# Weights of 176 sparse tiles fetched by GpSimd gathers, and one packed register word per dense tile on TensorE

## The edit

The weights of the 176 tiles no longer come from VectorE. VectorE brings each sparse tile's window number to all partitions, computes for each of its edges the place of its weight in the DRAM table of inverse counts, and GpSimd gathers the values, 128 of four bytes for each tile, ahead of its gathers of round 0. VectorE waits for them before round 1. The three words of a dense tile become one: the count in the low seven bits, the PSUM column in bit AW (1024), the place to open in bits AW and NOWHERE (2048). TensorE's sequencer takes them apart with ANDs and loads eight words at a time.

```diff
@@ constants
-    FEW = 4
+    FEW = 8
@@ tiles in SBUF
+        early = [b * NT // FB + i for b in range(FB) for i in range(WINS)]
+        inv_dram_col = inv_dram.rearrange("a (d o) -> (a d) o", o=1)
+        weight_at = e_i[:, 0:NT]
@@ GpSimd, ahead of round 0
+            pool.wait_ge(s_sparse, 1)
+            pool.wait_ge(s_inv_w, 16)
+            for t in early:
+                pool.indirect_dma_start(
+                    out=weight[:, t:t + 1], out_offset=None, in_=inv_dram_col,
+                    in_offset=bass.IndirectOffsetOnAxis(ap=weight_at[:, t:t + 1], axis=0)
+                ).then_inc(s_looked, 16)
+            pool.wait_ge(s_looked, 16 * len(early))
             gather(0, h0_table, g_src)
@@ TensorE, window numbers of the tiles
-                pe.matmul(banks[6 + half][0:1, 0:WB], order_col[:, :],
+                pe.matmul(banks[6 + half][:, 0:WB], order_col[:, :].to_broadcast([NW, P]),
                           win_ge[:, half * WB:(half + 1) * WB], start=True, stop=True)
@@ TensorE, build_counts
                     if k == 0:
-                        few = slice(3 * (t % TURNS), 3 * (t % TURNS + min(FEW, DT - t)))
                         _, turn = nc.values_load_multi_w_load_instructions(
-                            turns[t // TURNS][0:1, few], engines=[mybir.EngineType.PE],
-                            min_val=0, max_val=NOWHERE,
+                            turns[0:1, t:min(DT, t + FEW)], engines=[mybir.EngineType.PE],
+                            min_val=0, max_val=NOWHERE + AW + P - 1,
...
-                    after, at, opened = turn[3 * k:3 * k + 3]
+                    at = nc.s_assert_within(
+                        turn[k] & AW, 0, AW,
...
+                    opened = nc.s_assert_within(
+                        turn[k] & (NOWHERE + AW), 0, NOWHERE + AW,
...
                     if t:
-                        pe.wait_ge(s_free, after & 127)
+                        pe.wait_ge(s_free, turn[k] & (P - 1))
@@ VectorE, words for TensorE
+                dve.tensor_copy(weight[:, half * WB:(half + 1) * WB],
+                                banks[6 + half][:, 0:WB])
...
-            done(dve.tensor_copy(after_of, after_i))
             done(dve.tensor_scalar(set_of, after_i, 1, None, ALU.bitwise_and))
-            done(dve.tensor_scalar(set_of, set_of, float(-AW), float(AW), ALU.mult, ALU.add))
-            done(dve.scalar_tensor_tensor(open_of, set_of, float(-NOWHERE), is_new, ALU.add,
-                                          ALU.mult))
-            done(dve.tensor_scalar(open_of, open_of, float(NOWHERE), None, ALU.add))
-            done(dve.tensor_copy(turns[0], turns_i[:, 0:3 * TURNS]))
-            dve.tensor_copy(turns[1][:, 0:3 * (DT - TURNS)], turns_i[:, 3 * TURNS:3 * DT]
-                            ).then_inc(s_win, 1)
+            done(dve.tensor_scalar(set_of, set_of, float(-AW), float(AW + NOWHERE),
+                                   ALU.mult, ALU.add))
+            done(dve.scalar_tensor_tensor(set_of, is_new, float(-NOWHERE), set_of, ALU.mult,
+                                          ALU.add))
+            dve.tensor_tensor(turns, after_i, set_of, ALU.add).then_inc(s_win, 1)
@@ VectorE, sparse_edges: the place of each weight
+                done(dve.scalar_tensor_tensor(weight[:, :], weight[:, :], float(P), node[:, :],
+                                              ALU.mult, ALU.add))
+                done(dve.scalar_tensor_tensor(e_s, a_s, float(NPAD), weight[:, :],
+                                              ALU.mult, ALU.add))
+                done(dve.tensor_scalar(e_s, e_s, 0, None, ALU.max))
@@ VectorE, the loop over the DT dense tiles
                 if t == OH - 1:
                     sparse_edges()
-                    dve.wait_ge(s_inv_b, 16)
-                for k in range(weights_by(t), weights_by(t + 1)):
-                    if k % WINS == 0:
-                        _, wins = nc.values_load_multi_w_load_instructions(
...
-                    if k:
-                        dve.wait_ge(s_weight, k)
-                    edge_weights(early[k], wins[k % WINS]).then_inc(s_weight, 1)
-            dve.wait_ge(s_weight, len(early))
@@ VectorE, ahead of a round's tiles
+                if q == 0:
+                    dve.wait_ge(s_inv_b, 16)
+                if q == 1:
+                    dve.wait_ge(s_looked, 16 * len(early))
```

More of the change, by code:

```diff
@@ L58, in build_program @@
     FB = 22
-    FEW = 4
+    FEW = 8
     DA = 4
     NOWHERE = 2 * AW
-    assert NOWHERE + AW <= 6 * 512
+    assert NOWHERE + 2 * AW <= 8 * 512 and ND < P <= AW
     done_at = [(j + 1) * NT // NW for j in range(NW)]
@@ L158, in build_program @@
         assert K <= len(hcache0) and K <= len(hcaches)
-        turns = (hout[0:1, 1, D:R * D].bitcast(i32), hout[0:1, 3, D:R * D].bitcast(i32))
-        TURNS = (R - 1) * D // 3
-        assert DT <= 2 * TURNS and TURNS % FEW == 0
+        turns = hout[0:1, 3, D:D + DT].bitcast(i32)
+        assert DT <= (R - 1) * D
         slots = [msg[:, k, :] for k in range(MSGS)] + [hout[:, CW - 1, k * D:(k + 1) * D]
@@ L230, in build_program @@
         is_new = msg[0:1, 8:12, :].rearrange("p a b -> p (a b)")[:, 0:DT].bitcast(i32)
-        turns_i = msg[0:1, 0:8, :].rearrange("p a b -> p (a b)")[:, 0:3 * DT].bitcast(i32)
-        after_of, set_of, open_of = (
-            turns_i.rearrange("p (t v) -> p t v", v=3)[:, :, k] for k in range(3))
+        set_of = msg[0:1, 0:4, :].rearrange("p a b -> p (a b)")[:, 0:DT].bitcast(i32)
         before16 = small(EP, EP // 2 + 1, f16)[:, 0:EP]
@@ L358, in build_program @@
         s_free = sem("s_free")
-        s_weight = sem("s_weight")
+        s_looked = sem("s_looked")
         s_stored = [sem(f"s_stored{h}") for h in range(2)]
@@ L824, in build_counts @@
                     if k == 0:
-                        few = slice(3 * (t % TURNS), 3 * (t % TURNS + min(FEW, DT - t)))
                         _, turn = nc.values_load_multi_w_load_instructions(
-                            turns[t // TURNS][0:1, few], engines=[mybir.EngineType.PE],
-                            min_val=0, max_val=NOWHERE,
-                            skip_runtime_bounds_check_because="a count, 0, AW or NOWHERE")
-                    after, at, opened = turn[3 * k:3 * k + 3]
+                            turns[0:1, t:min(DT, t + FEW)], engines=[mybir.EngineType.PE],
+                            min_val=0, max_val=NOWHERE + AW + P - 1,
+                            skip_runtime_bounds_check_because="a count and two bits above it")
+                    at = nc.s_assert_within(
+                        turn[k] & AW, 0, AW,
+                        skip_runtime_bounds_check_because="the bit that AW is")
+                    opened = nc.s_assert_within(
+                        turn[k] & (NOWHERE + AW), 0, NOWHERE + AW,
+                        skip_runtime_bounds_check_because="the bits that AW and NOWHERE are")
                     if t:
-                        pe.wait_ge(s_free, after & 127)
+                        pe.wait_ge(s_free, turn[k] & (P - 1))
                         for c in range(KH):
@@ L1360, in edge_weights @@
                     ALU.is_equal, ALU.mult, accum_out=weight[:, t:t + 1])
-            early = [b * NT // FB + i for b in range(FB) for i in range(WINS)]
-            def weights_by(t):
-                return max(0, t - OH) * len(early) // (DT - OH)
             for t in range(DT):
@@ L1374, in _ @@
                     sparse_edges()
-                    dve.wait_ge(s_inv_b, 16)
-                for k in range(weights_by(t), weights_by(t + 1)):
-                    if k % WINS == 0:
-                        _, wins = nc.values_load_multi_w_load_instructions(
-                            win_i[0:1, early[k]:early[k] + WINS],
-                            engines=[mybir.EngineType.DVE], min_val=0, max_val=NW - 1,
-                            skip_runtime_bounds_check_because="a tile's window is below NW")
-                    if k:
-                        dve.wait_ge(s_weight, k)
-                    edge_weights(early[k], wins[k % WINS]).then_inc(s_weight, 1)
-            dve.wait_ge(s_weight, len(early))
             def edge_matrix(q, t):
```

## The program it belongs to

```python
# x: 3125 nodes x 256 features; 100000 edges (src, dst, etype), 4 relations
h = x @ W0
x = layernorm(x + segment_sum(h[src] * norm[:, None], dst))      # norm from degrees
cnt = zeros((N, 4)).at[dst, etype].add(1.0)
inv_deg = 1.0 / maximum(cnt[dst, etype], 1.0)                    # one weight per edge
for l in range(4):
    h = einsum('ni,rio->rno', X, weights[l])
    msg = h[etype, src] * inv_deg[:, None]
    agg = segment_sum(msg, dst)
    out = layernorm(agg + X @ root[l] + bias[l]) * gamma[l] + beta[l]
    X = elu(out) + X
x = layernorm(x0 + X)
```

## Baseline

| what | before |
|---|---|
| time, median of three runs | 4900.67 us (4900.0 to 4902.37) |
| the profiled execution's own time | 4904.83 us |
| its span | 4903.1 us |
| granted TensorE clock, mean over the span | 0.964 |
| busy: PE, DVE, POOL, ACT | 4431.8, 3604.9, 3115.5, 1371.1 us |
| chain that ended last | PE 72%, DVE 13%, issue 6%, DMA 4%, POOL 2% |

### Its profile

One profiled execution on the slowest core, in us unless ns is written; L12 is line 12 of the kernel. 1 busy time (PEld: TensorE's weight loads), 2 busy tenths in 40 slices (PEclk: granted clock), 3 DMA queues, 4 the chain that ended last, 5 costly groups with the idle time before them and its releaser, 6 DMA issues.

```text
span 4903.1 us, 78677 instructions
## 1 busy us (share of the span) xinstructions
PE 4431.8 (90%) x20383; PEld 3352.0 (68%) x20383; DVE 3604.9 (74%) x9782; ACT 1371.1 (28%) x3465; POOL 3115.5 (64%) x3096
## 2 busy tenths in 40 slices
PE   6688888577899999899999899999899999899997
PEld 5444444234688888688888688887688887677775
DVE  7998888689677777576766567776567676677775
ACT  1016666441465655111111111111111111011111
POOL 0028888200577776677776677776677776777775
PEclk9899999689999999899999999999999999999998
DMA  2000000652466666766667766666766666666666
GB/s 60 1 1 1 1 1 1 240 220 84 149 205 201 199 205 177 239 198 200 198 199 175 221 200 198 198 200 172 231 199 199 198 198 174 211 179 184 176 182 146
DMA packets 412021, 787.05 MB, mean 161 GB/s; under 512 B 76907, under 2 KB 168377, under 8 KB 411568
## 3 DMA queue, kind: packets, MB, share of 16 engines
q0 software_dynamic: 143040, 365.21, 29.1%
q1 hardware_dynamic: 267504, 415.79, 25.4%
q10 hardware_dynamic: 1152, 2.10, 0.1%
HBM read 666.59 MB, written 115.89 MB: 160 GB/s over the span
## 4 chain that ended last, share of the span: by engine, by line
PE 72%; DVE 13%; issue 6%; DMA 4%; POOL 2%; DVEq 2%; ACT 1%; SPq 1%; ACTq 0%; POOLq 0%
PE psum L744 33%; PE psum L767 23%; PE psum L699 7%; PE psum L802 2%; DVE arena L1222 2%; DVE arena L1284 2%; DVE arena L1271 2%; DMA msg<-h_table,g_rel 2%; PE psum L709 2%; DVE found L1357 1%; PE psum L837 1%; POOL msg L591 1%; PE psum L629 1%; DMA count_blocks<-emat 1%; DVE emat L1371 1%
## 5 line engine op out<-in xcount | busy, mean ns | idle before, releaser
L591 POOL DMA_INDIRECT msg<-h_table,g_rel x1776 | 1699.4, 957 | 621.8 <-issue 320.2
L1411 DVE TENSOR_TENSOR arena<-arena,psum 128x256 f32 x2780 | 1155.7, 416 | 781.7 <-PE psum L767 752.6
L767 PE MATMUL psum<-msg,emat 128*128 128x256 f32 x4448 | 1309.6, 386 | 91.6 <-DMA msg<-h_table,g_rel 52.8
L767 PEld LDWEIGHTS psum<-msg,emat 128*128 128x128 f32 x4448 | 844.5, 193 | 363.6 <-issue 212.7
L1390 DVE TENSOR_SCALAR emat<-iota,node,weight 128x128 f32<-128x128 f32 x2224 | 805.6, 364 | 82.1 <-issue 13.1
L744 PE MATMUL psum<-arena,emat 128*128 128x256 f32 x3200 | 830.6, 383 | 23.8 <-issue 23.8
L591 POOL DMA_INDIRECT msg<-h_table,g_src x448 | 432.5, 965 | 481.0 <-PE psum L767 374.4
L573 POOL DMA_INDIRECT placed_rows<-leaving,idx x300 | 439.7, 1466 | 423.4 <-issue 419.4
L744 PEld LDWEIGHTS psum<-arena,emat 128*128 128x128 f32 x3200 | 614.5, 192 | 113.7 <-issue 28.7
L591 POOL DMA_INDIRECT hout<-h_table,g_rel x448 | 428.2, 956 | 174.4 <-issue 86.8
L802 PE MATMUL psum<-arena,emat 125*128 125x453 f16 x2000 | 447.7, 358 | 83.7 <-DVE arena L1284 83.7
(11 more groups left out here) (248 smaller groups left out, 5379.0 us busy)
## 6 DMA issues: line engine op xcount, KB each, us to landing
emat<-count_blocks SPq DMA_DIRECT2D x496, 256.0 KB, 3.3
more_blocks<-count_blocks SPq DMA_DIRECT2D x496, 256.0 KB, 3.4
count_blocks<-emat SPq DMA_DIRECT2D x200, 256.0 KB, 2.3
h_table<-hout SPq DMA_DIRECT2D x100, 512.0 KB
msg<-h_table,g_rel POOLq DMA_INDIRECT x1776, 3.6
arena<-h_table SPq DMA_DIRECT2D x24, 512.0 KB, 7.8
msg<-h_table,g_src POOLq DMA_INDIRECT x448, 3.6
hout<-h_table,g_rel POOLq DMA_INDIRECT x448, 3.5
```

The costliest lines, as they stand in the source:

```text
L591: pool.indirect_dma_start(out=slots[n % RING], out_offset=None, in_=table[:, :], in_offset=bass.IndirectOffsetOnAxis(ap=rows[:, t:t + 1], ...
L767: pe.matmul(agg_ps[n % NPS], emat[:, n % BODY, :], slots[n % RING], start=True, stop=True).then_inc(s_mm, 1)
L1411: dve.tensor_tensor(a, a, agg_ps[n % NPS], ALU.add).then_inc(s_acc, 1)
```

## Timing with the edit

The edit hardly moved the run time (+0.26%).

| | before | after |
|---|---|---|
| time, median of 13 runs | 4903.73 us (4895.91 to 4909.67) | 4915.48 us (4910.73 to 4920.90) |
| span of the profiled execution | 4903.1 us | 4911.5 us |
| granted TensorE clock | 0.964 | 0.962 |
| TensorE instructions, 914 to 1085 us | 608 | 600 |
| TensorE instructions, 1085 to 1253 us | 776 | 754 |

The ratio is 1.0026, 95% interval 1.0018 to 1.0034: the kernel became 12 us slower, where about 42 us less were forecast. The build of the count blocks ends later, and the rest follows it: ScalarE's last copy of it starts at 1252.99 us before and at 1260.66 after, round 0's first matmul at 1263.65 and 1271.33, 7.7 us later both times.

The account below looks back on a forecast made before the run. The count-block build before round 0 was taken as the bound: first stage by stores, last by VectorE and TensorE. Savings of 20 and 22 us, about 42 together, gave 4859 us, 8 times in 10 between 4836 and 4885.

Parts of the forecast that it names:

- about 42 us less were forecast: Whole kernel: build of the count blocks shortened by 22 us in its last stage and 20 in its first.
- 0.75 us a tile, 22 us saved: Last 168 us of the build: 194 tiles at 0.73 to 0.77 us, 146 us in all, 22 saved.
- could take back part of it: TensorE in the build: two added ANDs a tile might undo part of the saving; no size given.
- the turn of 3.66 us, 0.9 of it idle: Last stage, TensorE: four tiles take 3.66 us, about 0.9 idle while the next twelve words are loaded.
- near its limit: Last stage of the build: VectorE, busy 156 us, and TensorE were both taken to be near their limit.
- 131 us of searches: VectorE in the build: 176 searches of 744 ns removed, with 27 us of issue before them.
- The first stage is held by its stores: First 171 us of the build: stores limit 72 sets to 2.1 us each, 151 us, 20 saved.
- one quick pair of sets (3.89 us): First stage: two sets took 3.89 us from copy to copy, 1.95 a set, while the stage shows 2.4.
- The gathers stay hidden: GpSimd during the build: 176 gathers at 1.25 us, 220 us from about 900 to 1120, before round 0 needs it.
- The feared 2 us a gather: Strongest contrary case, GpSimd: single values cost 2 us each, gathers end at 1252 us; no separate chance given.
- the 4925: Kernel time if gathers cost 2 us each: round 0 begins 25 us late, about 4925 us; no separate chance given.

## Looking back

### Why the prediction was wrong

The main cause: the change put two more ANDs a tile on TensorE's sequencer, which issues the matmuls of the count blocks, and they cost a little more than the smaller register loads gave back. With two such ANDs alone added to the kernel before, it took 4951.92 us in place of 4905.61, 46 us more. With the packed words alone, ANDs and smaller loads together, it took 4911.52 us in place of 4903.22, 8 us more. The difference, some 38 us, is what the smaller loads give. Taking the searches off VectorE did not make up for this, because TensorE by itself needs nearly as long for a tile as the two engines needed together.

**In the last stage of the build, a third of the register words and two ANDs a tile would bring TensorE to 0.75 us a tile, 22 us saved.** This step failed. The ANDs were named as something that "could take back part of it", but the sum had no price for them. Added alone, the two took a tile from 0.854 to 1.063 us. The loads, from 24 words in two to eight words in one for eight tiles, gave 0.176 us back (1.063 to 0.887). The whole change ran at 0.888 us a tile, where 0.75 was forecast and 0.854 was there before. In the time only 46 of the 73 us show that 350 times 0.209 would make: in the first half of the build, where stores are waited for as well, the added ANDs had cost only eight tiles by 1085 us. The pause for a load was also read too long: the turn of 3.66 us, 0.9 of it idle, was the longest of three in a row (the others took 3.26 and 3.51), and the mean of the stretch was 3.42.

**VectorE, busy for 156 of 168 us, is near its limit, so that taking 131 us of searches off it shortens the build.** The reading was right, and its worth was not. With GpSimd's gathers in place of the searches and the register words as before, the kernel took 4909.39 us against 4903.22 (ratio 1.0011, 1.0001 to 1.0020), and VectorE's wait for TensorE in the build went from 28.4 to 143.1 us. VectorE had 39% of the chain of waits there before, but TensorE's own pace, 0.846 us a tile, was only 8 ns quicker than the 0.854 that both had together. The relief could pay only with a quicker sequencer. When the column and the place to open were taken apart once for all tiles, in a kernel that has the gathers, a tile took 0.491 us and the kernel 4843.71 us, 62 less than before (its count blocks are not the right ones). With the searches VectorE was busy 0.81 us a tile (156.31 us for 194 tiles), so that pace could hardly be had beside them; this is an estimate, as no run had both.

**The first stage is held by its stores at 2.1 us a set, 20 us saved.** The limit was right in part, its size was wrong. The 2.1 leaned on one quick pair of sets (3.89 us). The whole change had 71 sets in these 171 us, 2.41 us each, and the kernel before 72. Even the kernel that takes the fields apart once, and issued a tile in 0.49 us where nothing held it, had 73 sets there, 2.34 us each, with 91.7 us of waits for stores. So the 20 us were not to be had beside the gathers; whether the stores would be quicker without them no run shows.

**The gathers stay hidden, 220 us from about 900 to 1120.** This was right. They started between 900.7 and 1125.6 us, 957 ns each with about 0.33 us between two, and GpSimd then stood idle for 118.8 us before it was needed again in round 0. The feared 2 us a gather did not come, so the 4915 us have nothing to do with the 4925 that were named for that case. ScalarE waited 73.2 us for stores, before 62.6. Whether this or something else makes the 6 us by which the gathers alone are slower is open: in that kernel's profiled execution (4903.4 us, the low end of its runs) the build ends when it ended before.

### What to carry to other kernels

When two engines take turns as the last one in a chain, the share of one in it is not what its relief gives: first find the pace of the other by itself (here a turn from load to load). Instructions that the busy table does not count, register loads and register arithmetic, can set TensorE's pace where a tile is only some 0.5 us of matmuls; price them by the time between two tiles, not by their own 32 ns. A register load was paid by the word here, so fewer words help and larger groups of the same words do not. Packing words to save loads is worth it only where taking them apart costs less: a word cost 64 ns and an AND held the sequencer for 93, so two words a tile were traded for two ANDs at a loss. Fields may be better taken apart by an engine that has time (here VectorE, which waited 159 us); no run here tried this.

### What the runs showed of the hardware

Three things I had not expected.

A register load on TensorE's queue took 592 ns for 8 words, 848 for 12 and 1616 for 24 (medians), in the stretch of 1135 to 1250 us, where few stores were left. Beside the stores of 914 to 1000 us the medians were 879, 1386 and 2242 ns. The Trainium skill, "DMA: Bandwidth & Descriptors", section "Latency and other measured facts", gives a floor of about 600 ns for such a load; the load of eight words agrees with it. In the runs here each further word added 64 ns.

Two ANDs of 32 ns each lengthened the interval between tiles by 0.17 to 0.20 us within a turn. The trace shows where more than their own 64 ns goes. Each of the two stands right ahead of the address arithmetic of a matmul pair, and that arithmetic starts 93 ns (median, from 1135 to 1250 us) after the AND does, both in the whole change and where the two ANDs are added alone: two of them are 0.186 us. Here is one of the two in the whole change, with its own time (least, median and greatest ns):

```profile
L849 PEldq ALU_OP  x129: 32/32/32, 1135.6 to 1249.3; - x129
```

The kernel before has no such AND there, so its weight load for the small matmuls followed with no idle time, where the two added ANDs left 0.21 us. TensorE's weight loads, before and then with the two ANDs added:

```profile
1200.76 0.22 PEld L816 LDWEIGHTS psum<-zeros 128*128 128x128 f16 x2
```

```profile
1200.44 0.22 PEld L816 LDWEIGHTS psum<-zeros 128*128 128x128 f16 x2 [0.21 <-issue]
```

Without the two ANDs and without any address work in the loop, tiles started 0.48 us apart (this is from the timeline of the kernel that takes the fields apart once):

```profile
1122.30 0.59 PE L849 MATMUL psum<-emat 128*128 128x512 f16 x2
...
1122.78 0.59 PE L849 MATMUL psum<-emat 128*128 128x512 f16 x2
```

The Trainium skill, "TensorE: Matmul & The Clock Gate", section "Wait — 56ns, not 53.3ns?", gives 215.7 ns from start to start for matmuls of 512 columns at 2.4 GHz; two of them are 0.43 us, which agrees with a tile of 0.48 us that has two small ones as well.

And longer pauses came with a lower clock. Stage 1085 to 1170 us, gathers in both, with loads of twelve and then of 24 words (the clock is the third number from the right):

```profile
1085.00:1170.00 85.00, 65.68 (x393) 37.28 (x391) 55.61 (x198) 24.70 (x46) 52.10 (x55) 1.00 0.52 177
```

```profile
1085.00:1170.00 85.00, 67.62 (x393) 35.17 (x391) 54.34 (x194) 24.70 (x46) 51.25 (x54) 0.88 0.52 176
```

At loads of 24 words TensorE stood idle for up to 2.65 us in this stage, at loads of twelve for 0.64 to 1.17, and its granted clock was 0.88 (part of the stage at 1.2 GHz) in place of 1.00 (2.4 GHz). Both executed 393 instructions in the stage. A long load is not needed for it: with loads of twelve words and the two ANDs added it was 0.82, where the kernel before had 0.98. At 1.2 GHz neighbouring tiles of the build stood 0.91 us apart in all these kernels, at 2.4 GHz 0.60 to 0.61 with plain words and 0.80 with the two ANDs.
